# The product of the attention keys with their reciprocal norm moved from VectorE to GpSimd, with the transposes of queries and keys parted and a new order of turns

## The edit

VectorE's turn with the keys' product (kn) keeps only the small product sc8. The product itself becomes a turn of its own on GpSimd, behind rnorm, and waits for the rotated keys. TensorE's transposes wait for the rotation alone, and ahead of the fifth of eight, the first of the keys, for GpSimd's product. The strings of PERIOD are all new (in the diff only that of SyncE is shown), GpSimd has two turns more for each thread, and BEGIN changes with them.

```diff
@@ -58,13 +58,13 @@
              "Lmin", "Lclip", "Gc", "rGc", "u", "O1", "dS1", "En",
              "A2a", "A2b", "O", "dS2", "lnc_stats", "lnc_agg", "lnc_eps", "lnc", "mid_x",
              "lnz_stats", "lnz_agg", "lnz_eps", "z",
-             *layered(["ss", "ss_clip", "t1", "t2", "rot", "kn", "sc8", "m0", "nb0", "m1", "nb1", "m2", "nb2",
+             *layered(["ss", "ss_clip", "t1", "t2", "rot", "sc8", "m0", "nb0", "m1", "nb1", "m2", "nb2",
                        "m3", "nb3", "p1", "p3", "rden", "oT", "x", "st_a", "st_b", "ln_agg", "ln_eps", "hn",
                        "hid", "hid2", "x2"]),
              "lnf_stats", "lnf_agg", "lnf_eps", "lnf", "out"]
 POOL_STEPS = ["XT_halo", "ln0_rstd", "gdot", "XT_keep", "O1_halo", "gcb", "Vu", "acc", "bd2", "O1_keep", "E1", "S1", "E2", "S2",
               "lnc_rstd", "lnz_rstd",
-              *layered(["halo", "keep", "rnorm", "rdb", "ln_rstd", "xb2"]), "lnf_rstd"]
+              *layered(["halo", "keep", "rnorm", "kn", "rdb", "ln_rstd", "xb2"]), "lnf_rstd"]
 
 
 STAGES = ([(s, None) for s in ("ln0", "xT", "qT", "kT", "tok", "s1a", "s1b", "cum", "gcT", "o1", "shift", "tok2",
...
 PERIOD = {
-    "sp": "BBDDDCDAAAACCCBBBBDDDDADAAACACCBCBDBBCACA",
+    "sp": "AADDDAADAACCCCBBBBDDDAADAADACCCCBBBCBBBCD",
...
 BEGIN = {
-    "sp": {"A": (3, 1), "B": (0, 1), "C": (2, 1), "D": (2, 1)},
-    "pool": {"A": (3, 1), "B": (23, 0), "C": (24, 0), "D": (4, 1)},
-    "act": {"A": (1, 1), "B": (35, 0), "C": (38, 0), "D": (7, 1)},
-    "pe": {"A": (1, 1), "B": (47, 0), "C": (0, 1), "D": (5, 1)},
+    "sp": {"A": (1, 1), "B": (2, 1), "C": (2, 1), "D": (2, 1)},
+    "pool": {"A": (2, 1), "B": (26, 0), "C": (26, 0), "D": (4, 1)},
+    "act": {"A": (0, 1), "B": (37, 0), "C": (38, 0), "D": (6, 1)},
+    "pe": {"A": (0, 1), "B": (50, 0), "C": (52, 0), "D": (4, 1)},
     "dve": {"A": (2, 1), "B": (58, 0), "C": (60, 0), "D": (8, 1)},
 }
 
@@ -525,6 +525,12 @@
                     pool.wait_ge(dve_done[u], at(dve_done, u, f"ss_clip_{l}"))
                     g.tensor_tensor(rnorm[u][:, :], ssq[u][:, :], mhalf[:, :], ALU.pow).then_inc(*I(u, f"rnorm_{l}"))
                     yield
+                    pool.wait_ge(dve_done[u], at(dve_done, u, f"rot_{l}"))
+                    pool.wait_ge(pool_done[u], at(pool_done, u, f"rnorm_{l}"))
+                    k = qkrot[u][:, INNER:2 * INNER].rearrange("p (h d) -> p h d", h=AH)
+                    g.tensor_tensor(k, k, rnorm[u][:, AH:2 * AH, None].to_broadcast([P, AH, AD]),
+                                    ALU.mult).then_inc(*I(u, f"kn_{l}"))
+                    yield
                 elif s == "rdT":
 
                     pool.wait_ge(dve_done[u], at(dve_done, u, f"rden_{l}"))
@@ -851,8 +857,10 @@
                     ins.then_inc(*I(u, f"qk_{l}"))
                     yield
                 elif s == "qkT":
-                    pe.wait_ge(dve_done[u], at(dve_done, u, f"kn_{l}"))
+                    pe.wait_ge(dve_done[u], at(dve_done, u, f"rot_{l}"))
                     for i in range(2 * AT):
+                        if i == AT:
+                            pe.wait_ge(pool_done[u], at(pool_done, u, f"kn_{l}"))
                         ins = tr(S[:, i * P:(i + 1) * P], qkrot[u][:, i * P:(i + 1) * P], ident[:, :])
                     ins.then_inc(*I(u, f"qkT_{l}"))
                     yield
@@ -1143,11 +1151,7 @@
                     dve.wait_ge(dve_done[u], at(dve_done, u, f"t2_{l}"))
                     v.tensor_tensor(qkrot[u], qkrot[u], big[u][:, 1024:2048], ALU.add).then_inc(*I(u, f"rot_{l}"))
                     yield
-                    dve.wait_ge(dve_done[u], at(dve_done, u, f"rot_{l}"))
                     dve.wait_ge(pool_done[u], at(pool_done, u, f"rnorm_{l}"))
-                    k = heads_of(qkrot[u][:, INNER:2 * INNER], AH)
-                    v.tensor_tensor(k, k, rnorm[u][:, AH:2 * AH, None].to_broadcast([P, AH, AD]),
-                                    ALU.mult).then_inc(*I(u, f"kn_{l}"))
                     v.tensor_scalar(sc8[u][:, :], rnorm[u][:, 0:AH], QK_SCALE, None,
                                     ALU.mult).then_inc(*I(u, f"sc8_{l}"))
                     yield
```

More of the change, by code:

```diff
@@ L78 @@
 PERIOD = {
-    "sp": "BBDDDCDAAAACCCBBBBDDDDADAAACACCBCBDBBCACA",
[L80 to L89, removed]
+    "sp": "AADDDAADAACCCCBBBBDDDAADAADACCCCBBBCBBBCD",
+    "pool": "CACDCCAACDBCBBDBDAABDDDACDDCAAADBAAACCCDCDCCAABACBBCBCDBBBBBDABBCDADACCCDADDABABBCAABDCCADBB"
+          "BDCADDABDDCBDBAAAC",
+    "act": "ABADAAADCCCADCBCABDABCCACBBACCCBDDBDAABADCBCDCBBADDDDDCDAABCCCBAAADBACCDCABDCBDBABDDCBBACDCA"
+          "BBDDDAACACDDBCBABDDCAAACAABCBACABDCCDBDCBCBBBBABADDBCDADDCBDCADB",
+    "pe": "DACBBADADABCCCDDADDBADBABCDCAADCAADCAABCCACCDACDCDACBACABDBCDCCBBDBBABDDBADDBCBDDCADBCBBADAC"
+          "ACADDCAACDABDCCBDCDBADDBBCACACDBBACCDBABDACADBDCAACBCDDBBADBACBDCABAADBCABABAADCCADDCBDDCBDC"
+          "BCABBCBBAABBDADCABCDACBDCBCB",
+    "dve": "DBCCBCCCDAACDABDBAABBBACDDBADCADACACCDCCADDACADCBACDADBCDCAACBCABAACABBDCCBDDCDCCBCABAADDBDA"
+          "CBBCBDDBCDBCCDDBABABABDBCBCDCAADCDAAACBBBABCCDADBBCADABCBCBCDDDBDCBADBDCDADABDCDBBBAAAADDCCC"
+          "CCBAABACAADCBDAADACDCABBBBCDABDCBCBADABBCDBDCBDDBDCCABBDADBBDAACAAADDCAD",
 }
 BEGIN = {
[4 rows of a table removed]
[4 rows of a table added]
     "dve": {"A": (2, 1), "B": (58, 0), "C": (60, 0), "D": (8, 1)},
```

## The computation

```python
def l2norm(t):
    return t / jnp.clip(jnp.linalg.norm(t, axis=-1, keepdims=True), 1e-12)
...
    q = l2norm(q) * qs
    k = l2norm(k) * ksc
    q, k = rotary_xpos(q, k)
    o = local_attention(q, k, v)
```

## The kernel as it stood

| what | value |
| --- | --- |
| median of 3 runs | 1938.06 us (1937.13 to 1938.07) |
| the profiled execution | 1937.04 us, span 1935.3 us |
| TensorE (PE) busy | 1849.8 us, 96% |
| VectorE (DVE) busy | 1569.2 us, 81% |
| ScalarE (ACT) busy | 1068.5 us, 55% |
| GpSimd (POOL) busy | 715.2 us, 37% |
| chain that ended last | PE 60%, DVE 25%, issue 9%, POOL 4% |

### Its profile

The page is one execution under the profiler, slowest core; times in us unless marked ns, Lnnn a source line. Parts: engine busy times, 40 slices in busy tenths (PEclk is TensorE's granted clock), DMA queues, the critical chain, the costliest instruction groups (busy, mean ns, idle before and its releaser), DMA issues.

```text
span 1935.3 us, 40692 instructions
## 1 busy us (share of the span) xinstructions
PE 1849.8 (96%) x14976; PEld 1405.8 (73%) x14976; DVE 1569.2 (81%) x4819; ACT 1068.5 (55%) x2572; POOL 715.2 (37%) x1073
## 2 busy tenths in 40 slices
PE   6999999999999999999999999999999999999998
PEld 4568865878758787587875878658786687866877
DVE  7977899668996789967899678996789867899675
ACT  3356655565465654656545565455654556546563
POOL 3633255322552225422254222542226422264221
PEclk8999999999999999999999999999999999999999
DMA  7010100101000010010100101001010010100101
GB/s 232 2 38 24 56 20 2 38 25 57 18 12 31 21 57 18 12 38 17 55 18 13 37 28 50 12 14 37 28 54 7 14 36 28 54 7 14 36 27 36
DMA packets 60341, 64.02 MB, mean 33 GB/s; under 512 B 17116, under 2 KB 42224, under 8 KB 60144
## 3 DMA queue, kind: packets, MB, share of 16 engines
q1 hardware_dynamic: 55536, 57.24, 8.9%
q10 hardware_dynamic: 4608, 4.20, 0.6%
HBM read 19.43 MB, written 4.19 MB: 12 GB/s over the span
## 4 chain that ended last, share of the span: by engine, by line
PE 60%; DVE 25%; issue 9%; POOL 4%; ACT 2%; DMA 0%; SPq 0%; POOLq 0%; DVEq 0%; ACTq 0%
PE psum L938 11%; PE psum L849 7%; PE psum L950 6%; PE psum L907 5%; PE psum L916 5%; PE psum L890 5%; PE psum L839 4%; DVE big L993 4%; PE psum L872 4%; PE psum L696 3%; DVE V L1005 2%; PE psum L856 2%; PE psum L823 1%; PE psum L897 1%; POOL zz L526 1%
## 5 line engine op out<-in xcount | busy, mean ns | idle before, releaser
L409 POOL TENSOR_TENSOR rstd<-ve,mhalf 128x1 f32<-128x1 f32 x192 | 106.3, 554 | 739.6 <-DVE ve L1207 482.6
L938 PE MATMUL psum<-hT,w 128*128 128x128 f32 x2560 | 325.3, 277 | 3.7 <-DVE big L1224 2.8
L938 PEld LDWEIGHTS psum<-hT,w 128*128 128x128 f32 x2560 | 304.4, 191 | 23.2 <-issue 15.6
L557 ACT ACTIVATE big<-big,gr 128x256 f32<-128x256 f32 (+1 forms) x512 | 294.3, 579 | 25.0 <-DVE gr L1171 23.8
L526 POOL TENSOR_TENSOR zz<-zz,mhalf 128x16 f32<-128x16 f32 x64 | 186.4, 2913 | 144.9 <-DVE zz L1125 144.9
L849 PE MATMUL psum<-wqkv,hT 128*128 128x512 f32 x512 | 231.5, 595 | 0.0
L557 ACT ACT_TABLE_LOAD x172 | 220.7, 1283 | 3.8 <-PEq L1254 0.8
L557 ACT ACTIVATE big<-psum 128x512 f32<-128x512 f32 (+2 forms) x192 | 135.7, 720 | 139.6 <-PE psum L849 134.3
L1165 DVE CUSTOM_DVE_ANT_0 big<-psum,band 128x256 f32<-128x256 f32 (+1 forms) x512 | 186.9, 402 | 28.2 <-issue 26.7
L557 ACT ACTIVATE hT<-psum 128x256 f32<-128x256 f32 x128 | 49.0, 383 | 240.3 <-PE psum L830 131.7
L950 PE MATMUL psum<-w,big 128*128 128x256 f32 x768 | 178.2, 382 | 3.5 <-DVE big L1224 3.1
(11 more groups left out here) (143 smaller groups left out, 3702.2 us busy)
## 6 DMA issues: line engine op xcount, KB each, us to landing
K<-K SPq DMA_DIRECT2D x64, 256.0 KB, 2.4
V<-V SPq DMA_DIRECT2D x64, 256.0 KB, 2.5
K<-x SPq DMA_DIRECT2D x32, 128.0 KB, 2.3
x<-x SPq DMA_DIRECT2D x32, 128.0 KB, 2.3
out<-V ACTq DMA_DIRECT2D x32, 128.0 KB, 1.8
w<-w SPq DMA_DIRECT2D x6, 640.0 KB
hT<-X SPq DMA_DIRECT2D x64, 56.0 KB, 1.9
wqkv<-wqkv SPq DMA_DIRECT2D x2, 1536.0 KB
```

What stands on the lines that cost most here:

```text
L409: g.tensor_tensor(rstd[u][:, :], ve[u][:, :], mhalf[:, 0:1], ALU.pow).then_inc(*I(u, name))
L557: return nc.scalar.activation(out_, in_, func, **kw)
L938: ins = mm(S[:, c + n * P:c + (n + 1) * P], w1_s[l][:, k, o + j * P:o + (j + 1) * P], hT[u][:, k, 1:P + 1], start=k == 0, stop=k == KD - 1)
```

## Forecast, written ahead of the run

The prediction took TensorE and VectorE to bound the kernel in turns within each period. Of a direct gain of at most 16 us it counted two thirds, 11 us: 1938 - 11 = 1927 us, range 1907 to 1950 us.

## Measured

New time over old: 1.0033, so close to no change.

The changed kernel takes 1943.87 us (median of 6, 1942.03 to 1946.34) against 1937.43 us (median of 6): ratio 1.0033, with a 95% interval of 1.0020 to 1.0046. It is slower by 6.4 us.

What follows compares the result with a forecast made beforehand.

Steps and rivals of the forecast that it cites:

- What bounds the kernel: TensorE is full in attention and feed-forward, VectorE in the linear-attention stages; work taken from VectorE pays only in the latter.
- the size of the relief: Three of eight products per period lie where VectorE is full: at most 16 us in eight periods, two thirds counted, 11 us.
- It fits: On GpSimd, busy for 37% of the span, the 64 products take some 70 to 85 us and find room.
- TensorE standing in the middle of the transposes: Key product late behind GpSimd's other work: 0.4 us lost in each of 64, 26 us, giving 1953 us; slower: chance 0.24.
- The new order of turns, left unpriced: It moves every engine's queue; no row prices it, so it only widens the range on both sides.

## Afterwards

### Why the prediction was wrong

The time forecast was 1927 us, faster; measured were 1943.9 us, slower by 6.4 us, though inside the range of 1907 to 1950.

**Main cause.** The product is not free on GpSimd, because it holds small VectorE operations that run beside it, and the new order of turns puts TensorE at half clock for a moment in most periods. With the old turns and the product on GpSimd alone the kernel took 1940.6 us against 1938.1 before, and with the product left out altogether 1928.7 against 1938.0: what leaves VectorE is worth 9.3 us, and what arrives on GpSimd costs 11.9. The new turns add the rest, 3.3 us (1943.9 against 1940.6), or 3.9 us if each is held against the kernel before of its own timing. With sixteen additional transposes in the two waits of TensorE that stand ahead of the half clock the changed kernel took 1937.3 us, 6.5 less, and was level with the kernel before. That is 3.3 us less than with the old turns: with most of the half clock gone, what the new turns gain at start and end shows.

**What bounds the kernel: right, and the size of the relief nearly so.** The prediction counted three of eight products in the stretch where VectorE is full, 16 us at most, and took two thirds, 11 us. With the product left out and the old turns the kernel is 9.3 us faster.

**"It fits": the step that failed.** The prediction looked at GpSimd's busy share, 37%, and charged the 64 products there (1042 ns each, near the 1064 ns that it counted with) only with 0.4 us of latency. It didn't ask what VectorE does meanwhile. sc8, a small scaling of 128x8 elements, stands close behind the rotation, whose end starts the keys' product, and so runs beside it: with the old turns its mean rose from 179 ns (product left out) to 390 ns, single ones from 0.17 to 1.01 us, ending with the GpSimd operation. Two other small operations of 128x16 elements, a product of the linear-attention stages and the clip of the squared sums, were held to 0.75 and 0.95 us (0.41 and 0.31 without the product) in the same way, the clip beside another GpSimd operation that now falls on it. VectorE's busy time went from 1529.8 us without the product to 1551.1 with it on GpSimd, so about half of the 44.7 us taken off came back, and most of that in the very stretch where VectorE sets the pace. There, three products of 0.69 us, 2.1 us, had left; the three operations just named and a second sc8 of 0.63 us took 2.3 us more than in the run without the product. The Trainium skill, "SBUF — State Buffer", section "Who interferes with whom", says that VectorE and GpSimd share a pair of ports that one operation holds to its end, and that VectorE contends for it in a two-port mode, which tensor_scalar can enter, and in tensor_tensor with two inputs in SBUF. The trace agrees on the holding: 1.01 instead of 0.17 us, ended with the other engine's operation; in which mode the tensor_scalar ran it does not show.

**TensorE standing in the middle of the transposes, priced at 26 us: it hardly occurred.** It waited there once in 64 times, 0.4 us. The slower side came about by another way than the one named.

**The new order of turns, left unpriced: it carries the larger part of the loss.** It did two things. Start and end became shorter, by 7 us (of the span, 273.1 us lay outside the stretch from the first period's first rotation to the eighth's before, 265.9 after). And the waits in the linear-attention stages fell together: 1.44 and 0.69 us with 1.2 us of small transposes between them, after which the granted clock was 0.51 for the next 3.4 us. A period with such a stretch took 241.9 us, one without 240.3, though it had the same two waits; before it was 239.8, and with the product on GpSimd and the old turns 240.2. The stretches are in all profiles with the new turns (also with the product on VectorE, 1951.8 us, and with it left out, 1932.9 us) and, behind the start, in none with the old ones, whose granted clock is 0.997. The Trainium skill, "TensorE: Matmul & The Clock Gate", section "What's actually happening", says that the gate knows 1.2 and 2.4 GHz and goes by how busy the engine has been of late. The trace agrees on both levels and on idle time before the fall (1.44 and 0.69 us), though once the same waits brought none.

**How the 11.9 us divide.** Of the two profiles with the old turns, the one with the product on GpSimd is 13.2 us longer than the one without it; 11.0 us of that lie in the seven stretches from one first rotation to the next, 1.5 us in nearly each, and 2.2 us at start and end. VectorE runs the same operations in the same order in both and falls behind at the four held operations alone, by 1.5 us in all, and keeps that to the end of the period. So in the periods the loss is VectorE's held operations. GpSimd's own queue doesn't account for it: TensorE waited 3.6 us in all for a copy that queued behind the product, and with the product one turn later that wait was gone, but the period was 240.5 us instead of 240.2 and the kernel took 1942.7 us.

**What stays open.** What makes the 2.2 us at start and end no reading here shows. And why the clock fell in five periods and not in the sixth, with the same two waits, no run shows.

### What to carry to other kernels

Before work goes from VectorE to GpSimd, list what VectorE does in the same moment, above all the small operation that waits for the same event: if it is held until the moved one ends, the relief can be spent. Price a move by two runs, the work left out and the work moved; their difference is what it costs in the new place. And when an order of work is laid anew, look at the granted clock by windows, not only at the busy shares: here two short waits side by side were followed by half clock, while before the change single waits of up to 1.3 us in the full periods were not, and work without any use put into them gave the time back.

### What the hardware showed unexpectedly

- A VectorE product of 128x8 elements took 1.01 us instead of 0.17 beside a GpSimd product of 1.15 us.
- TensorE fell to half clock (0.51 in 3.4 us) though it was busy for 18.04 of the 20 us around; what it did before was to wait 1.44 and 0.69 us. In one of six full periods of the same profile, with the same two waits, it didn't fall, and that period was 1.6 us shorter.
- Additional TensorE work, 1.42 and 0.71 us in each period, made the kernel faster by 6.5 us.
- Four small VectorE operations, held by 2.3 us in all, made a period of 238.7 us longer by 1.5 us; a fifth, held to 0.63 us where VectorE isn't full, cost nothing.
